# Attention scores from two 12-bit parts of q and k in one fp32r stack, heads in two row halves of the array

**Profiler page.** How to read it: one execution, slowest core, us unless ns; L and a number is a source line. 1 busy time by engine, 2 the same in 40 slices (tenths; PEclk the granted TensorE clock), 3 DMA queues, 4 the chain that set the end, 5 groups by cost and what they waited for, 6 DMA issues and landing times.

```text
span 229.8 us, 5244 instructions
## 1 busy us (share of the span) xinstructions
PE 197.6 (86%) x1667; PEld 137.4 (60%) x1667; DVE 172.1 (75%) x409; ACT 132.0 (57%) x283; POOL 116.3 (51%) x125
## 2 busy tenths in 40 slices
PE   7884976899699969997899789997999879888972
PEld 2552753576377747785678557785776746545631
DVE  5872877657966875989698949987998698644582
ACT  2441331586368845895589528964895557796111
POOL 7758359116533676268726862487349602431430
PEclk9999797999889997999999979999999999999996
DMA  6999938978987979666976694878975784100011
GB/s 164 321 295 156 195 74 120 136 116 103 163 89 102 112 150 101 90 99 115 192 107 95 117 182 81 104 115 168 135 116 86 158 119 54 46 1 22 27 46 46
DMA packets 29954, 27.11 MB, mean 118 GB/s; under 512 B 3568, under 2 KB 29936, under 8 KB 29936
## 3 DMA queue, kind: packets, MB, share of 16 engines
q1 hardware_dynamic: 29936, 26.89, 69.9%
HBM read 5.77 MB, written 2.10 MB: 34 GB/s over the span
## 4 chain that ended last, share of the span: by engine, by line
PE 45%; DMA 17%; SPq 15%; DVE 9%; ACT 7%; issue 5%; POOL 1%; DVEq 0%; ACTq 0%; POOLq 0%
DMA ksm<-kp 12%; PE ps_m L908 10%; SPq L333 8%; PE ps_s L880 7%; PE ps_t L896 7%; PE ps_m L830 6%; PE ps_m L840 5%; PE ps_m L926 4%; DMA qst<-shift_lo 4%; DVE qp L656 2%; SPq L346 2%; SPq L341 2%; PE ps_m L868 2%; ACT qf L495 2%; ACT xn L523 2%
## 5 line engine op out<-in xcount | busy, mean ns | idle before, releaser
L669 DVE TENSOR_REDUCE negmax<-ps_s 128x2 f32<-128x512 f32 x128 | 85.0, 684 | 30.0 <-PE ps_s L880 29.7
L592 ACT ACTIVATE probs<-ps_t 128x512 f32<-128x512 f32 x128 | 74.2, 592 | 45.3 <-PE ps_t L896 45.0
L880 PE MATMUL ps_s<-ksm,qsm 112*128 112x256 bf16 x256 | 50.5, 283 | 14.9 <-DMA ksm<-kp 13.3
L896 PE MATMUL ps_t<-qst,kst 98*128 98x256 bf16 x256 | 50.2, 279 | 4.0 <-DMA qst<-shift_lo 3.0
L880 PEld LDWEIGHTS ps_s<-ksm,qsm 112*128 112x128 bf16 x256 | 24.7, 101 | 22.5 <-issue 11.4
L908 PE MATMUL ps_m<-probs,vx 128*32 128x256 f32 x512 | 36.8, 408 | 1.2 <-ACT probs L592 1.1
L896 PEld LDWEIGHTS ps_t<-qst,kst 98*128 98x128 bf16 x256 | 19.3, 98 | 22.8 <-issue 12.4
L418 POOL TENSOR_TENSOR rstd<-ve,half_neg 128x2 f32<-128x2 f32 x16 | 11.1, 696 | 35.7 <-DVE ve L609 35.7
L908 PEld LDWEIGHTS ps_m<-probs,vx 128*32 128x32 f32 x512 | 14.2, 113 | 14.6 <-issue 8.9
L445 POOL TENSOR_TENSOR onT_t<-onT,onT_cut 128x512 fp32r<-128x512 f32 x7 | 8.9, 1278 | 27.3 <-DVE onT_cut L624 27.3
L439 POOL TENSOR_TENSOR ctx_t<-ctx_s,ctx_cut 128x512 fp32r<-128x512 f32 x8 | 10.2, 1279 | 21.4 <-DVE ctx_cut L624 21.4
(11 more groups left out here) (105 smaller groups left out, 361.3 us busy)
## 6 DMA issues: line engine op xcount, KB each, us to landing
qst<-qp SPq DMA_DIRECT2D x48, 128.0 KB, 5.1
kst<-kp SPq DMA_DIRECT2D x48, 128.0 KB, 4.9
qsm<-qp SPq DMA_DIRECT2D x24, 128.0 KB, 4.2
ksm<-kp SPq DMA_DIRECT2D x24, 128.0 KB, 4.1
ctx_s<-in_ctxT SPq DMA_DIRECT2D x8, 256.0 KB, 3.7
out<-x_s SPq DMA_DIRECT2D x7, 256.0 KB, 2.2
x_s<-in_x SPq DMA_DIRECT2D x1, 1536.0 KB, 8.8
x_s<-in_x SPq DMA_DIRECT2D x2, 256.0 KB, 3.9
```

The source lines that it names most:

```text
L592: nc.scalar.activation(probs[:, s % RING, :], ps_t[s % 2][:].rearrange("p k q -> p (k q)"), ACT.Exp, scale=SCALE).then_inc(exp_done, 1)
L669: nc.vector.tensor_reduce(negmax[:, h // TURN, s, h % TURN:h % TURN + 2], scored[:], axis=AX.X, op=ALU.max, negate=True).then_inc(s_read, 1)
L880: last = nc.tensor.matmul(ps_s[filled_bank][:, j, :], qsm[b.par][0:SMALL_ROWS, h, s * P:(s + 1) * P], ksm[b.par][0:SMALL_ROWS, h, :], star ...
L896: last = nc.tensor.matmul(ps_t[h % 2][:, k, :], kst[b.par][0:STACK, h, k * P:(k + 1) * P], qst[b.par][0:STACK, h, :], start=True, stop=True)
```

**Starting point.**

| what | value |
|---|---|
| time, median of 3 runs | 235.16 us (233.06 to 240.47) |
| profiled execution, its time | 231.6 us |
| its span in the profile | 229.8 us |
| PE (TensorE matmuls) busy | 197.6 us, 86% |
| PEld (weight loads) busy | 137.4 us |
| DVE (VectorE) busy | 172.1 us, 75% |
| ACT (ScalarE) busy | 132.0 us, 57% |
| POOL (GpSimd) busy | 116.3 us, 51% |
| DMA, hardware queue | 26.89 MB, 69.9% of 16 engines |
| chain of waits: PE, DMA, SPq (SyncE's queue) | 45%, 17%, 15% |
| granted TensorE clock, mean | 0.954 |

**Task.**

```python
x = x + xattn(layernorm(x), ctx)     # q from x, k and v from ctx
x = x + ffn(layernorm(x))            # 8-bit quantised activations, ternary weights

# xattn
q, k, v = heads(xn @ Wq + bq), heads(ctx @ Wk + bk), heads(ctx @ Wv + bv)
attn = softmax(einsum('bhqd,bhkd->bhqk', q, k) * HEAD_DIM ** -0.5)
return einsum('bhqk,bhkd->bhqd', attn, v) @ Wo + bo
```

**Change tried.** q and k are cut into two parts: a head (float32 with the low 12 bits masked off) and the rest. A stack has three products of parts (48 rows), in fp32r, and the same stack serves both score passes; the small stacks, their zero rows and the third parts are gone. Even heads lie in rows 0 to 49 of the array, odd heads in rows 64 to 113. In each slot the shifted pass uses one side and the first pass the other (head s^1), and their four matmuls alternate. Each stack block is still 128 KB, in 1 KB packets; a batch has 6 for q and 6 for k, all issued in the iteration before its first pass, which waits for all 12. The row maximum is split in two by VectorE before it is transposed, instead of after. The stacks have three buffers instead of two, the kst buffers are filled whole with ones at the start, and the loop over batches 2 to 5 is unrolled.

```diff
-TERMS = 6
+SIDES = 2
+SIDE = P // SIDES
+TERMS = 3
-Q_PARTS = (0, 0, 1, 0, 2, 1)
-K_PARTS = (0, 1, 0, 2, 0, 1)
-SMALL = 3
+Q_PARTS = (0, 1, 0)
+K_PARTS = (0, 0, 1)
+STACKS = 3
...
+def side(h):
+
+    return h % SIDES
+
+
+def across(s):
+
+    return s ^ 1
...
-            def whole_stack(name, dst, order, b):
-
-                wait(sp, t_done, HEADS * (b.n - 1))
-                for t in sorted(range(TERMS), key=lambda t: order[t]):
-                    if order[t] == 2 and 2 not in order[:t]:
-                        sp.wait_ge(lo_made[name], b.n + 1)
-                    sp.dma_start(dst[b.par][block_rows(t), :, :], parts[name][b.par][order[t]][:]).then_inc(stacks_in[b.par], 16)
+            def stack(name, dst, order, part, b):
+
+                if part == 0:
+                    wait(sp, t_done, HEADS * (b.n - STACKS + 1))
+                    sp.wait_ge(head_made[name], b.n + 1)
+                else:
+                    sp.wait_ge(tail_made[name], b.n + 1)
+                for t in [t for t in range(TERMS) if order[t] == part]:
+                    for g in range(SIDES):
+                        rows = slice(g * SIDE + t * HD, g * SIDE + (t + 1) * HD)
+                        sp.dma_start(dst[b.buf][rows, :, :].bitcast(F32),
+                                     parts[name][b.par][part][:, g * SEQ:(g + 1) * SEQ]).then_inc(stacks_in[b.buf], 16)
...
-                if new.exists():
-                    whole_stack("q", qst, Q_PARTS, new)
                 if i.exists():
                     shift_rows(i, 1)
-                if new.exists():
-                    whole_stack("k", kst, K_PARTS, new)
                 if prep.exists():
-                    small_stack("q", qsm, Q_PARTS, 0, prep)
-                    small_stack("q", qsm, Q_PARTS, 1, prep)
+                    if starts(prep):
+                        sp.wait_ge(ones_made, 1)
+                        sp.wait_ge(pool_ones_made, 2)
+                    stack("q", qst, Q_PARTS, 0, prep)
+                    stack("q", qst, Q_PARTS, 1, prep)
                 if new.exists():
                     shift_rows(new, 0)
                 if prep.exists():
-                    small_stack("k", ksm, K_PARTS, 0, prep)
-                    small_stack("k", ksm, K_PARTS, 1, prep)
+                    stack("k", kst, K_PARTS, 0, prep)
+                    stack("k", kst, K_PARTS, 1, prep)
...
+            for n in (0, 2):
+                nc.gpsimd.memset(kst[n][:].bitcast(F32), 1.0).then_inc(pool_ones_made, 1)
...
-                nc.vector.tensor_copy(parts[name][b.par][0][:], full[name][:]).then_inc(hi_made[name], 1)
...
+                cut(parts[name][b.par][0], full[name]).then_inc(head_made[name], 1)
...
+            def scores(b, s, half, rows):
+
+                h = across(s)
+                n = HEADS * b.n + s
+                if half == 0:
+                    wait(pe, s_read, n + 1 - S_BANKS)
+                at = slice(side(h) * SIDE, side(h) * SIDE + rows)
+                last = nc.tensor.matmul(ps_s[n % S_BANKS][:, half, :], qst[b.buf][at, h // SIDES, half * P:(half + 1) * P],
+                                        kst[b.buf][at, h // SIDES, :], start=True, stop=True)
...
+            def shifted_scores(b, h, half, rows):
+
+                if half == 0:
+                    wait(pe, exp_done, HEADS * b.n + h - 1)
+                at = slice(side(h) * SIDE, side(h) * SIDE + rows)
+                last = nc.tensor.matmul(ps_t[h % 2][:, half, :], kst[b.buf][at, h // SIDES, half * P:(half + 1) * P],
+                                        qst[b.buf][at, h // SIDES, :], start=True, stop=True)
...
+                    for half in range(ST):
+                        if i.exists():
+                            shifted_scores(i, s, half, STACK)
+                        if new.exists():
+                            scores(new, s, half, CORE)
```

More of the change, by code:

```diff
@@ L68, with __init__ @@
 FLT_MAX = 3.4028234e38
-TWO_ONES = float(np.uint32(0x3F803F80).view(np.float32))
 HEAD_BITS = -(1 << 12)
 class Batch:
-    def __init__(self, half, par):
-        self.half, self.par = half, par
-        self.n = half * 2 + par
+    def __init__(self, n):
+        self.n = n
+        self.half, self.par = n // 2, n % 2
+        self.third, self.buf = n // STACKS, n % STACKS
     def __add__(self, off):
-        t = self.par + off
-        return Batch(self.half + t // 2, t % 2)
+        return Batch(self.n + off)
     def exists(self):
-        return not isinstance(self.n, int) or 0 <= self.n < BATCHES
+        return 0 <= self.n < BATCHES
+def side(h):
+    return h % SIDES
+def across(s):
+    return s ^ 1
 def wait(engine, sem, value):
@@ L102 @@
 S_BANKS = 3
[L105 to L110, removed]
 def starts(b):
-    return isinstance(b.n, int) and b.n == 0
+    return b.n == 0
 def ahead(b):
-    return isinstance(b.n, int) and b.n == 1
+    return b.n == 1
 def ends(i):
-    return isinstance(i.n, int) and i.n == BATCHES
+    return i.n == BATCHES
 def late_outputs(b):
-    return isinstance(b.n, int) and b.n == BATCHES - 2
+    return b.n == BATCHES - 2
 def is_split(b):
-    return not isinstance(b.n, int) or b.n < BATCHES - 1
+    return b.n < BATCHES - 1
 FIRST, LAST = -2, BATCHES + 1
-LOOP = (2, 6)
 def filled_before(kind, i):
@@ L149, in filled_before, with schedule @@
     return next((e for e in earlier if e[1].exists()), None)
[L152 to L163, removed]
+def schedule(iteration):
+    for n in range(FIRST, LAST + 1):
+        iteration(Batch(n))
 def build(nc, x, ctxT, wq, bq, wk, bk, wv, bv, wo, bo, wfT, bf, act_scale, out):
@@ L211, in build @@
         xnT = sb("xnT", [P, DT, SEQ])
-        parts = {n: [[sb(f"{n}p{i}_{par}", [P, DT * SEQ], BF16) for i in range(3)] for par in range(2)] for n in "qk"}
+        parts = {n: [[sb(f"{n}p{i}_{par}", [P, DT * SEQ]) for i in range(2)] for par in range(2)] for n in "qk"}
         full = {n: sb(f"{n}f", [P, DT * SEQ]) for n in "qk"}
-        rest = {n: sb(f"{n}r", [P, DT * SEQ]) for n in "qk"}
-        qst, kst = two("qst", [P, HEADS, SEQ], BF16), two("kst", [P, HEADS, SEQ], BF16)
-        qsm, ksm = two("qsm", [P, HEADS, SEQ], BF16), two("ksm", [P, HEADS, SEQ], BF16)
+        qst, kst = ([sb(f"{n}{m}", [P, ROWS, SEQ], F32R) for m in range(STACKS)] for n in ("qst", "kst"))
         vx = two("vx", [P, ST, HEADS, 32])
-        negmax = sb("negmax", [P, TURNS, ST, TURN])
-        shift_hi = sb("shift_hi", [TURN, TURNS, SEQ], BF16)
-        shift_lo = sb("shift_lo", [TURN, TURNS, SEQ], BF16)
+        negmax = sb("negmax", [P, TURNS, ST, SIDES, TURN // SIDES])
+        cutmax = sb("cutmax", [P, TURNS, ST, SIDES, 2, TURN // SIDES])
+        shift = sb("shift", [2 * TURN, TURNS, SEQ])
         probs = sb("probs", [P, RING, ST * SEQ])
@@ L262, in build @@
         nmr1_made, xn_made, xnT_made = sem("nmr1_made"), sem("xn_made"), sem("xnT_made")
-        hi_made, full_made, rest_made, mid_made, lo_made = (
-            {n: sem(f"{n}_{w}_made") for n in "qk"} for w in ("hi", "full", "rest", "mid", "lo"))
+        full_made, head_made, tail_made = ({n: sem(f"{n}_{w}_made") for n in "qk"} for w in ("full", "head", "tail"))
         vx_made = sem("vx_made")
         bv_wide_made, bias_filled, bias_made = sem("bv_wide_made"), sem("bias_filled"), sem("bias_made")
-        stacks_in, small_in = ([sem(f"{w}_in{par}") for par in range(2)] for w in ("stacks", "small"))
-        s_done, s_read, shift_hi_made, shift_made = sem("s_done"), sem("s_read"), sem("shift_hi_made"), sem("shift_made")
+        stacks_in = [sem(f"stacks_in{m}") for m in range(STACKS)]
+        s_done, s_read, cutmax_made, shift_made = sem("s_done"), sem("s_read"), sem("cutmax_made"), sem("shift_made")
         shift_in = [sem(f"shift_in{g}") for g in range(TURNS)]
@@ L322, in _ @@
             sp.dma_start(scale_in[:], over_partitions(act_scale)).then_inc(late_in, 16)
[L324 to L333, removed]
-            def whole_stack(name, dst, order, b):
-                wait(sp, t_done, HEADS * (b.n - 1))
-                for t in sorted(range(TERMS), key=lambda t: order[t]):
-                    if order[t] == 2 and 2 not in order[:t]:
-                        sp.wait_ge(lo_made[name], b.n + 1)
-                    sp.dma_start(dst[b.par][block_rows(t), :, :], parts[name][b.par][order[t]][:]).then_inc(stacks_in[b.par], 16)
+            def stack(name, dst, order, part, b):
[9 more added lines that the diff above has]
+                                     parts[name][b.par][part][:, g * SEQ:(g + 1) * SEQ]).then_inc(stacks_in[b.buf], 16)
             def shift_rows(b, g):
                 sp.wait_ge(shift_made, TURNS * b.n + g + 1)
-                heads = slice(g * TURN, (g + 1) * TURN)
-                sp.dma_start(qst[b.par][CORE:CORE + 1, heads, :], shift_hi[:, g, :]).then_inc(shift_in[g], 16)
-                sp.dma_start(qst[b.par][CORE + 1:CORE + 2, heads, :], shift_lo[:, g, :]).then_inc(shift_in[g], 16)
```

(124 more changed lines are left out.)

39 lines of the change are left out of this document (14 added, 25 removed).

**Estimate beforehand.** It took a loop through five engines as the bound: periods add 10 us, the first batch 3 to 4; last batches gain 5, faster landings 2; sum about +6. Forecast 241 us, range 228 to 252.

**Effect.** The kernel now needs 28.9% more time.

The changed kernel takes 301.10 us (median of 10 runs, 294.75 to 309.77); the kernel before took 233.17 (10 runs, 228.43 to 240.47). That is slower by 68 us, and no run of either kernel comes near the other's. The ratio of the undisturbed runs alone (of the changed kernel the two at 294.75 and 298.66) is 1.289, 95% interval 1.260 to 1.318. The profiled execution took 300.26 us, with a span of 298.5.

A forecast was written before the change was run, and what follows sets the result against it.

The forecast's parts named there:

- the period grows by 1.5 us: In the loop from one batch's scores to the next: period of 23.07 us grows by 1.5 in seven batches, or 10 us.
- Six more issues, 3.4 us: In SyncE's queue between q's head and the next scores: fourteen issues at 0.66 take 9.2 us, 3.4 more than before.
- The landing, 4.2 us in the kernel before, to become faster on emptier queues, 2 us less over the whole kernel: Landing of k's last block, for which TensorE waits: faster than 4.18 us on emptier queues, taking about 2 us more off.
- Score pairs in row halves give back 0.8 us: In TensorE's 16 pairs before q's eviction: overlapping row halves give up to 1.8 us; ScalarE and VectorE let through perhaps 0.8.
- The cast becomes the masking operation, 1.1 us less: On VectorE after q's eviction: the 1.50 us cast becomes masking at 0.41 where GpSimd leaves it alone, returning 1.1 us.
- The first batch waits 3 to 4 us more: At the start of the kernel: the first batch waits for six more issues, 3 to 4 us.
- The last batches gain 5 us: At the end, with no stacks to load: cheaper score passes and less work on VectorE gain some 5 us.

**Why the prediction was wrong.**

The prediction forecast 241 us, slower by 8, and the kernel took 301, slower by 68. The direction and the place were right: all twelve block copies of a batch (six of q, six of k) had been moved into the loop that sets the period, from q's projection over its head, the copies and their landing to the next batch's scores. The size was wrong by a factor of eight.

**The main cause.** At each batch TensorE waits for twelve 128 KB blocks that start only after q's head is made, and it pays for each wait again with a half clock. With both score passes reading stacks that were already there, and every copy still made, the kernel took 251.1 us instead of 301.1: this wait with its consequences is 50 of the 68 us. With the copies and waits of the changed kernel left as they are and 22 matmuls on zeros put into each wait, it took 282.0: 19 us are the low clock after the waits. The other 31 are the wait itself, by subtraction.

**The step that failed: "the period grows by 1.5 us".** It grew by 6.3 us in the period that was followed piece by piece (23.1 to 29.4) and by 8.1 in the mean (22.9 to 31.0). Two of its terms were mis-sized. From q's first issue to the next scores the loop was to grow by the 3.4 us of six more issues, less a little for faster landings; it grew by 5.0, from 10.2 to 15.2. And the clock stood at nothing and cost 3.1 us a period. Term by term:

- *Six more issues, 3.4 us.* Measured 9.7 us of issues instead of 5.8, so 3.8. Right in size, but it was taken for the bound. Issuing half of k's blocks from a second queue left the stretch from q's first issue to the next scores at 14.9 us in the mean (15.2 before that edit), while blocks of half the bytes, as many issues, shortened it to 12.5. The issues overlap the moving of the data, and the moving is longer.
- *The landing, 4.2 us in the kernel before, to become faster on emptier queues, 2 us less over the whole kernel.* Wrong in sign. The mean DMA share did fall, from 69.9 to 43.8%, but the blocks now come as one burst that keeps all 16 engines busy for 12 us. The last landing took 5.4 us. A mean over the span says nothing of the queue in the stretch where the loop waits for it.
- *Score pairs in row halves give back 0.8 us.* They gave nothing. The two passes overlap, but four matmuls take 0.43 us where four took 0.44 before, and the six products behind them take 0.91 instead of 0.72. Reading all rows, in sequence, cost about the same (periods of 23.0 and 23.3 us where the score passes do not wait for the copies).
- *The cast becomes the masking operation, 1.1 us less.* About right in that period: q's first issue follows the end of q's eviction by 0.5 us instead of 1.5. Over the eight batches the operation took 0.70 us in the mean (the cast 1.00), not the 0.41 that was put in.
- *The clock* was not in the sum at all, without a reason given, and this is the term that failed most plainly. The trace before already had it: sixteen vx products took 1.06 us behind one wait and 1.82 behind another:

```profile
133.39 1.82 PE ps_m L908 x16
```

Longer waits, of 4.4 to 6.0 us, made the slow case the rule: behind one of 5.7 us the granted clock was 0.52 for 5 us, behind the next, of 4.4 us, 0.50 for 13 us. The Trainium skill, in "TensorE: Matmul & The Clock Gate", section "HAM oscillation", describes a loop of short bursts and DMA waits that starts every round at the low clock. This trace agrees: behind all six of these waits the granted clock was 0.50 to 0.57 for 5 us.

**"The first batch waits 3 to 4 us more."** Its first scores began at 29.7 us instead of 23.3, 6.4 later: six more issues (3.9), a last landing of 7.8 instead of 6.6, and a q projection that itself ran at a lower clock (eight products in 3.63 us instead of 2.53).

**"The last batches gain 5 us."** They lost 11.5 us, counted from the last eviction of q. One wait for the blocks stands there too, with the clock at 0.50 for 8 us behind it, and the shifted pass alone takes 0.43 us a head in a row half, 0.22 to 0.34 before.

**The range** (228 to 252) was built from these terms one by one. Its upper end assumed that each would be a little larger, not that a longer wait brings a second cost and that twelve copies in one burst queue behind one another.

What the 18 us are that remain when the score passes no longer wait for the copies is known in part. Up to batch 1's eviction of q there are 7.8: the twelve blocks of batch 0 are still waited for, and behind that wait the clock was 0.50 from 30 to 38 us, where the kernel before had 0.99. The six periods hold 2.5, and the end, where the clock fell for 12 us, 8. When the score matmuls also read all 128 rows, 6 of these 8 went; the reason for the clock there was not found. The late waits for VectorE's new operation on the row maxima (5.9 us in seven waits of TensorE in the kernel of 251.1 us) were not tried by themselves.

**What to carry to other kernels.**

Before you cut bytes or copies, ask for each that is left how long it stands between its producer and the engine that waits for it: with a third fewer copies the kernel lost 50 us here, because all that were left had to arrive between one operation and the next. Price a burst by how fast the DMA engines move it in a stretch where they are full, not by a single landing or by the mean share. And where a change lengthens TensorE's wait, add what the half clock takes after it (3.1 us a period here); matmuls on zeros in the wait are a cheap test, worth 19 us here.

**What the runs showed of the hardware.**

- Twelve copies of 128 KB from 128 partitions into 16 partitions each, in 1 KB packets, move at 124 to 131 GB/s with the engines full (165.5 to 174 us). With a second issuing queue the stretch from q's first issue to the next scores stayed at 14.9 us (15.2 with one). In blocks of half the bytes and half the packets it took 12.5.
- Behind waits of TensorE of 4.4 to 6.0 us the granted clock was 0.50 to 0.57 for 5 us, and behind one of them 0.50 for 13 us, with TensorE busy. Behind the same waits filled with matmuls on zeros it was 1.00.
- Two fp32r matmuls of 256 columns, one in rows 0 to 49 and one in rows 64 to 113, start together. The gain goes where matmuls of this form alternate with full-array ones: six full-array products between two such passes take 0.91 us instead of 0.71, and the second pair starts 0.22 us after the first (0.13 with bf16).
- VectorE's two operations on 128x16 elements, 0.17 and 0.18 us in the median, took 1.25 and 1.20 us where they ran beside GpSimd's subtractions of 128x512 elements.
